# A six-phase decoder: step lists per engine, full-height scores, and cross outputs gathered in PSUM

### What is the reference?

```python
x = _layernorm(x + self_attn(x))            # 16 heads of 16, causal
x = _layernorm(x + cross_attn(x, ctx, pos)) # 32 heads of 8, axial rotation of q and k, 128 context rows
x = _layernorm(x + lora_ffn(x))             # top 2 of 8 experts, hidden 1024, gelu
x = _layernorm(x + latent_attn(x))          # 16 heads; latent q 128, latent kv 64, rotated part 64, causal
x = _layernorm(x + cross_attn(x, ctx, pos)) # other weights
x = _layernorm(x + bit_ffn(x))              # silu(gate) * val, weights rounded to -1, 0, 1
# every attention: softmax(q k^T * scale) v, then an output projection
```

### What was edited?

- Each engine has a step list of its own (ORDERS), written out, in place of its share of one schedule. PT is listed by half group.
- Scores of self and cross attention: the matmul takes all 128 rows of `qkT` and of a `kdiag` block. There is one block for each group (40 in all in place of 20), with masks of twice the columns.
- `shifted` goes; the subtraction writes `probs`, and the exponential works in place.
- In cross attention three groups share a turn. `v_cross` has, for each head, 27 columns of which 9 are used and the rest zero; the slice of 32 starts at another offset for each slot, and the three matmuls add up in one PSUM bank. The copy, the second transpose and the normalisation come once a turn: 3 for each sequence in place of 8.
- In the latent phase the matmul that made the swapped halves of the rotated part goes; VectorE reads the halves across rows from the first result.

```diff
-def order_of(phases):
-    units = [(ph, s) for ph in phases for s in range(NB)]
-    for u, line in [(0, START)] + list(enumerate(SCHEDULE)):
...
+def walk(engine, phases, steps):
+    for unit, name in steps_of(engine):
+        ph, s = phases[unit // NB], unit % NB
+        word = name.rstrip("0123456789")
...
@@ PE: Q, latent queries
-                    for j in range(HG):
-                        mm = pe.matmul(back[64:128, j * T:(j + 1) * T], w_cat[:, HG * g + j, 96:160], qcT[:, s, :],
-                                       start=True, stop=True)
-                    mm.then_inc(sem["qswap_ps"], 1)
@@ PE: S
-                        rows = slice(g % 2 * 64, g % 2 * 64 + 64)
-                        keys = kdiag[rows, s, HG * (g // 2):HG * (g // 2 + 1), :]
-                        mm = pe.matmul(sbank[:, :], qkT[rows, s, g * 2 // ph.groups, :],
-                                       keys.rearrange("p h t -> p (h t)"), start=not ph.causal, stop=True)
+                        mm = pe.matmul(sbank[:, :], qkT[:, s, g * 2 // ph.groups, :],
+                                       kdiag[:, s, HG * g:HG * (g + 1), :].rearrange("p h t -> p (h t)"),
+                                       start=not ph.causal, stop=True)
@@ PE: PV and PO
+                    turn, slot = divmod(g, ph.together)
+                    own = pv_bank[(ph.turns * s + turn) % 2]
...
+                            at = HEAD_0 + HEAD_W * h - SLOT_W * slot
+                            mm = pe.matmul(own[OVW * j:OVW * (j + 1), 0:T],
+                                           v_cross[:, s, at:at + OVW], probsT[:, g % 2, j, :],
+                                           start=(slot == 0), stop=(g == ph.groups_of(turn)[-1]),
+                                           skip_group_check=True)
...
-                def PO(s, g, ph=ph):
+                def PO(s, turn, ph=ph):
@@ DVE: rotation of the latent queries
-                    dve.wait_ge(sem["qswap_ps"], ph.at("qswap_ps", s, g))
-                    V.tensor_tensor(rope_b[64:128, g % 2, :, :], back[64:128, :].rearrange("p (h t) -> p h t", h=HG),
-                                    bc(sinT, 1, HG), ALU.mult).then_inc(sem["q_read"], 1)
+                    for to, source in ((64, 96), (96, 64)):
+                        V.tensor_tensor(rope_b[to:to + 32, g % 2, :, :],
+                                        front[source:source + 32, :].rearrange("p (h t) -> p h t", h=HG),
+                                        bc(sin_q[to:to + 32, :], 1, HG), ALU.mult).then_inc(sem["q_read"], 1)
@@ DVE: M
-                    V.tensor_tensor(shifted[:, g % 2, :, :], s_bank[g % 2][:, :].rearrange("p (h t) -> p h t", h=HG),
+                    V.tensor_tensor(probs[:, g % 2, :, :], s_bank[g % 2][:, :].rearrange("p (h t) -> p h t", h=HG),
@@ POOL: masked keys, now one step for each group
-                    for g in range(ph.groups // 2):
-                        chunk = g * 4 // ph.groups
-                        mask = self_mask[:, :] if ph.kind == "self" else cross_mask[:, g % 2 * HG:(g % 2 + 1) * HG]
-                        P.tensor_tensor(kdiag[:, s, HG * g:HG * (g + 1), :], bc(qkT[:, s, 2 + chunk, :], 1, HG),
-                                        bc(mask, 2, T), ALU.mult).then_inc(sem["k_diag"], 1)
+                    chunk, k = divmod(g, ph.groups // 2)
+                    mask = (self_mask if ph.kind == "self" else cross_mask)[:, k * HG:(k + 1) * HG]
+                    P.tensor_tensor(kdiag[:, s, HG * g:HG * (g + 1), :], bc(qkT[:, s, 2 + chunk, :], 1, HG),
+                                    bc(mask, 2, T), ALU.mult).then_inc(sem["k_diag"], 1)
```

More of the change, by code:

```diff
@@ L41 @@
 CROSS_H, CROSS_D = 32, 8
+CROSS_SLOTS = 3
+SLOT_W = CROSS_D + 1
+HEAD_W = CROSS_SLOTS * SLOT_W
+HEAD_0 = HEAD_W - SLOT_W
 LAT_H, KVR = 16, 64
@@ L57, in __init__ @@
         self.groups = heads // HG
+        self.together = CROSS_SLOTS if kind == "cross" else 1
+        self.turns = -(-self.groups // self.together)
         self.layer = index // 3
@@ L65, in signals, with groups_of @@
             self.totals[name] = self.base[name] + NB * per
+    def groups_of(self, turn):
+        return range(self.together * turn, min(self.together * (turn + 1), self.groups))
     def at(self, name, s, k=None):
@@ L71, in at, with steps_of @@
         return self.base[name] + per * s + (per if k is None else k + 1)
-START = ("warm0 xT warm1 qk qkT angles v S0 R0 M0 sines >xT X0 S1 R1 M1 >qk")
-SCHEDULE = [
[11 rows of a table removed]
-    ">spread",
[16 rows of a table removed]
-]
-def order_of(phases):
-    units = [(ph, s) for ph in phases for s in range(NB)]
-    order = []
-    for u, line in [(0, START)] + list(enumerate(SCHEDULE)):
[L135 to L149, removed]
+UNITS = "abcdefghijkl"
+ORDERS = {
[19 rows of a table added]
+        "l.y"),
+    "ACT": (
[15 rows of a table added]
+    "DVE": (
[6 rows of a table added]
+        "d.aggr d.var d.xn e.W1 e.zT e.D0 f.ru0 e.D1 e.A f.ru1 f.ru2 f.ru3 f.ru4 e.y e.stats e.aggr e.var f.wsum "
[10 rows of a table added]
+        "l.hscale1 k.y l.round0 l.round1 k.stats k.aggr k.var k.xn l.y l.stats l.aggr l.var l.xn"),
+    "POOL": (
[4 rows of a table added]
+        "j.K7 i.var k.residual j.var l.residual k.var l.var b.qk a.qk"),
+}
+def steps_of(engine):
+    return [(UNITS.index(token[0]), token[2:]) for token in ORDERS[engine].split()]
+def walk(engine, phases, steps):
+    for unit, name in steps_of(engine):
+        ph, s = phases[unit // NB], unit % NB
+        word = name.rstrip("0123456789")
+        if name == word:
+            steps[ph.index][word](s)
+        else:
+            steps[ph.index][word](s, int(name[len(word):]))
 def bc(ap, axis, n):
@@ L175, in build_decoder @@
             ph.signals(xT_ps=1, xT_sb=1, s_ps=G, row_max=G, s_sub=G, p_exp=G, pT_ps=2 * G, pT_sb=2 * G, pv_ps=G,
-                       rec=G, o_norm=G, oT_ps=rounds, oT_sb=rounds)
+                       rec=ph.turns, o_norm=ph.turns, oT_ps=rounds, oT_sb=rounds)
         if ph.kind in ("self", "cross"):
-            ph.signals(v_ps=1, v_sb=1, ov_sb=G, po_ps=G, qk_ps=1, qk_sb=1, qkT_ps=1, qkT_sb=1, k_diag=G // 2)
+            ph.signals(v_ps=1, v_sb=1, ov_sb=ph.turns, po_ps=ph.turns, qk_ps=1, qk_sb=1, qkT_ps=1, qkT_sb=1, k_diag=G)
         if ph.kind == "cross":
@@ L199, in front_read, with v_of @@
         return [(sem[name], before.at(name, t)) for name in FRONT_READ[before.kind]]
+    def v_of(s):
+        heads = v_cross[:, s, HEAD_0:HEAD_0 + HEAD_W * (CROSS_H - 1) + OVW]
+        return heads[:, 0:HEAD_W * CROSS_H].rearrange("p (h c) -> p h c", h=CROSS_H)
     def x_ready(ph, s):
@@ L218, in build_decoder @@
         causal = sb("causal", [128, HG, T], BF16)
-        self_mask = sb("self_mask", [128, HG])
-        cross_mask = sb("cross_mask", [128, 2 * HG])
+        self_mask = sb("self_mask", [128, 2 * HG])
+        cross_mask = sb("cross_mask", [128, 4 * HG])
         lat_cos = sb("lat_cos", [T, 2 * 32])
@@ L276, in build_decoder @@
                           for i in range(2)]
-        cosT, sinT = [sb(name, [128, T])[64:128, :] for name in ("lat_cosT", "lat_sinT")]
+        cos_q, sin_q = [sb(name, [128, T]) for name in ("lat_cosT", "lat_sinT")]
+        cosT, sinT = cos_q[64:128, :], sin_q[64:128, :]
         logit = sb("logit", [T, NB, E])
@@ L321, in build_decoder @@
             w[name] = sb("w_" + name, [128] + shape[1:])[0:shape[0]]
-        w_cat = sb("w_cat", [QR, LAT_H, 160])
+        w_cat = sb("w_cat", [QR, LAT_H, 128])
         w_vo = sb("w_vo", [128, LAT_H // 2, D])
@@ L356, in build_decoder @@
         wabs, wsum, wsum_ps = semaphore("wabs"), semaphore("wsum"), semaphore("wsum_ps")
-        FILLS = 11
+        FILLS = 10
         N_CONST = len(CONST_TILES)
@@ L361, in build_decoder @@
                        for p in range(6)]
-        weight_count = [16 * len(names) for names in weight_dmas]
+        weight_count = [16 * (len(names) + (p == 3)) for p, names in enumerate(weight_dmas)]
         block = ctx.enter_context(nc.Block())
@@ L553, in S, with PT @@
                     else:
-                        rows = slice(g % 2 * 64, g % 2 * 64 + 64)
-                        keys = kdiag[rows, s, HG * (g // 2):HG * (g // 2 + 1), :]
-                        mm = pe.matmul(sbank[:, :], qkT[rows, s, g * 2 // ph.groups, :],
-                                       keys.rearrange("p h t -> p (h t)"), start=not ph.causal, stop=True)
+                        mm = pe.matmul(sbank[:, :], qkT[:, s, g * 2 // ph.groups, :],
+                                       kdiag[:, s, HG * g:HG * (g + 1), :].rearrange("p h t -> p (h t)"),
+                                       start=not ph.causal, stop=True)
                     mm.then_inc(sem["s_ps"], 1)
-                def PT(s, g, ph=ph):
+                def PT(s, k, ph=ph):
+                    g, half = divmod(k, 2)
                     pe.wait_ge(sem["p_exp"], ph.at("p_exp", s, g))
[L562 to L565, removed]
```

(120 more changed lines are left out.)

55 lines of the change are left out of this document (22 added, 33 removed), and 81 rows, old and new, of tables (ORDERS, SCHEDULE).

### What does the profiler show before the change?

The page is one execution under the profiler, slowest core; times in us unless marked ns, Lnnn a source line. Parts: engine busy times, 40 slices in busy tenths (PEclk is TensorE's granted clock), DMA queues, the critical chain, the costliest instruction groups (busy, mean ns, idle before and its releaser), DMA issues.

```text
span 258.8 us, 4321 instructions; the slowest of 8 cores (254.4 to 258.8 us)
## 1 busy us (share of the span) xinstructions
PE 226.4 (87%) x1448; PEld 146.2 (57%) x1448; DVE 174.7 (68%) x452; ACT 121.7 (47%) x289; POOL 65.8 (25%) x89
## 2 busy tenths in 40 slices
PE   7669999999999998978899879989999999975562
PEld 7224445465644547957788778978656445442131
DVE  0193667568666872684388756788796886778983
ACT  2044455446465675477333135242354466564350
POOL 3040407316200000240365032357313700011001
PEclk9795999999999999999999999999999999999767
DMA  4789999200040008500000000000003100000001
GB/s 96 193 196 333 327 303 255 84 3 0 0 165 0 4 0 280 210 0 0 3 1 4 0 0 3 0 0 3 0 0 127 61 0 3 0 0 3 1 0 41
DMA packets 9365, 17.43 MB, mean 67 GB/s; under 512 B 4256, under 2 KB 6560, under 8 KB 8320
## 3 DMA queue, kind: packets, MB, share of 16 engines
q1 hardware_dynamic: 9344, 17.16, 21.4%
HBM read 16.89 MB, written 0.26 MB: 66 GB/s over the span
## 4 chain that ended last, share of the span: by engine, by line
PE 65%; DVE 15%; issue 7%; ACT 4%; POOL 4%; DMA 2%; SPq 0%; POOLq 0%; DVEq 0%; ACTq 0%
PE bank L556 15%; PE bank L565 8%; PE bank L589 6%; PE bank L729 3%; PE bank L634 3%; PE bank L521 3%; PE bank L525 3%; PE bank L464 3%; PE bank L596 3%; DMA w_self<-in_self_qkv 2%; PE bank L694 2%; POOL kdiag L1358 2%; PE bank L652 2%; PE bank L584 1%; PE bank L647 1%
## 5 line engine op out<-in xcount | busy, mean ns | idle before, releaser
L1059 DVE TENSOR_REDUCE row_max<-bank 128x4 f32<-128x512 f32 x48 | 33.0, 688 | 18.9 <-PE bank L556 17.5
L556 PE MATMUL bank<-kdiag,qkT 64*128 64x512 f32 x80 | 44.7, 652 | 0.3 <-issue 0.2
L842 ACT ACTIVATE probs<-shifted 128x512 f32<-128x512 f32 x48 | 30.3, 632 | 24.7 <-DVE shifted L1067 24.2
L1067 DVE TENSOR_TENSOR shifted<-bank,row_max 128x512 f32<-128x512 f32 x48 | 33.2, 691 | 4.2
L851 ACT COPY probsT<-bank 128x256 f32<-128x256 f32 x96 | 30.6, 370 | 7.0 <-PE bank L565 6.2
L1373 POOL TENSOR_TENSOR rs<-var,minus_half 128x1 f32<-128x1 f32 x12 | 6.6, 547 | 98.4 <-DVE var L1127 98.4
L565 PE MATMUL bank<-ident,probs 128*128 128x128 f32 x192 | 31.1, 285 | 0.0
L565 PEld LDWEIGHTS bank<-ident,probs 128*128 128x128 f32 x192 | 21.5, 143 | 8.5 <-issue 7.2
L859 ACT COPY ov_sb<-bank 128x128 f32<-128x128 f32 x40 | 10.6, 266 | 20.3 <-PE bank L589 19.5
L1358 POOL TENSOR_TENSOR kdiag<-qkT,cross_mask 128x512 f32<-128x512 f32 x16 | 17.2, 1105 | 3.1 <-ACT qkT L810 3.1
L589 PE MATMUL bank<-probsT,v_cross 128*32 128x128 f32 x256 | 15.3, 284 | 2.0 <-ACT probsT L851 1.7
(11 more groups left out here) (205 smaller groups left out, 430.2 us busy)
## 6 DMA issues: line engine op xcount, KB each, us to landing
raw<-in_lat_o SPq DMA_DIRECT2D x1, 2048.0 KB, 19.0
w_lora_w<-in_lora_w SPq DMA_DIRECT2D x1, 1280.0 KB, 20.8
raw<-in_lat_kv SPq DMA_DIRECT2D x1, 1024.0 KB, 9.5
w_lora_w<-in_lat_q SPq DMA_DIRECT2D x1, 1024.0 KB, 12.4
w_lora_w<-in_lora_w SPq DMA_DIRECT2D x1, 1024.0 KB, 4.8
raw<-in_bit_gate SPq DMA_DIRECT2D x1, 1024.0 KB, 7.2
raw<-in_bit_val SPq DMA_DIRECT2D x1, 1024.0 KB, 9.7
raw<-in_bit_out SPq DMA_DIRECT2D x1, 1024.0 KB, 12.0
```

The lines of the kernel that those rows point to most:

```text
L556: mm = pe.matmul(sbank[:, :], qkT[rows, s, g * 2 // ph.groups, :], keys.rearrange("p h t -> p (h t)"), start=not ph.causal, stop=True)
L842: nc.scalar.activation(probs[:, g % 2, :, :], shifted[:, g % 2, :, :], ACT.Exp, scale=float(ph.scale)).then_inc(sem["p_exp"], 1)
L1059: V.tensor_reduce(row_max[:, g % 2, :], s_bank[g % 2][:, :].rearrange("p (h t) -> p h t", h=HG), AX_X, ALU.max).then_inc(sem["row_max"], 1)
L1067: V.tensor_tensor(shifted[:, g % 2, :, :], s_bank[g % 2][:, :].rearrange("p (h t) -> p h t", h=HG), bc(row_max[:, g % 2, :], 2, T), ALU.su ...
```

### What were the times without the change?

| quantity | value |
|---|---|
| time, median of 3 (lowest, highest) | 262.73 us (261.81, 273.62) |
| the profiled execution's own time | 260.89 us |
| its slowest core's span | 258.8 us |
| TensorE matmuls (PE), busy | 226.4 us, 87% |
| VectorE (DVE), busy | 174.7 us, 68% |
| ScalarE (ACT), busy | 121.7 us, 47% |
| GpSimd (POOL), busy | 65.8 us, 25% |
| chain that ended last | PE 65%, DVE 15%, issue 7%, ACT 4%, POOL 4%, DMA 2% |

### Faster or slower?

Change in run time: -5.2%.

The changed kernel takes 248.5 us (247.56 and 249.39 us), a ratio to the kernel before, 262.1 us on the same terms, of 0.948 with a 95% interval of 0.939 to 0.957. That is 13.7 us less, and clearly faster.

A forecast was written before the change was run, and what follows sets the result against it. The prediction took TensorE to bound the kernel except in the tail. From 262.7 us it took 8.7 (rotation), 6.1 (transposes), 4 (scores) and 5 (step lists), and added 4 (GpSimd): 242.9, predicted as 243 us, range 234 to 254 us.

The forecast's parts named there:

- TensorE's bound, and that its work comes off in full: Before 235 us: TensorE, busy 226.4 of 258.8 us, bounds the kernel; time taken from it comes off nearly in full.
- the rotation's matmuls: TensorE's matmuls of the swapped rotation go: 8.7 us less.
- 20 transposes: Cross attention: 20 of 40 output transposes go from TensorE, at 0.303 us each, 6.1 us less.
- Scores over 128 rows: Attention scores: a 128-row score may let the next weight load go ahead, about 0.1 us each of 40, 4 us.
- the charge of 4 us: GpSimd's extra masks, 20 us more work, can hold back a sequence's first scores and slow VectorE: 4 us added.
- the rival that they would hold each cross sequence's scores back by some 4 us: Cross sequences: GpSimd's longer mask row delays scores some 4 us; part of the 268 us slow case, chance 0.05.
- Step lists: Lists per engine fill part of TensorE's 32 us idle; 5 us less outside the start and the tail.
- the tail: 235 to 259 us: TensorE works only 10.68 of 24.00 us, VectorE 18.12; this stretch should stay.
- The wait that their order did not foresee: New step lists meet unforeseen waits; with delayed cross scores this gives back all gains, at about 268 us.
- the slow rival: Cross scores delayed some 4 us by masks, plus unforeseen list waits: about 268 us; slower by over 2%, chance 0.05.

### Why was the prediction right in its outcome and wrong in most of its terms?

The forecast was 243 us, between 234 and 254 us, and faster with a chance of 0.88; the changed kernel took 248.5 us. The direction and the range hold. The sum does not, term by term: five of its terms were off by a factor of two or more, or in sign, a stall was not seen, and the errors went both ways. That the time fell into the range is so in part luck: step lists worth some 16 us more than was counted against a wait of some 13 us that no term of the sum held.

**Main cause of the outcome.** Three things make up the 13.7 us. The step lists, one list of steps for each engine, are worth 21.1 us: with the same other parts the kernel took 256.1 us in the common schedule and 235.0 us with the lists, once one wait in them was moved. The scores over 128 rows are worth 8.5 us alone: the kernel before with only these changed took 252.8 us (ratio 0.968). And one wait in VectorE's list takes some 13 us back: with it at the place where its weights are needed the kernel took 235.0 us in place of 248.5 (13.5 us, or 12.9 by the ratios to the kernel before). The other parts together cost a little in that schedule: all parts in the common schedule gave 5.5 us (ratio 0.979), less than the scores alone. By the ratios 5.5 + 21.1 - 12.9 is the 13.7 us. What the lists would be worth without the other parts was not run, and part of their 21.1 us is a cost of these parts that they avoid.

**TensorE's bound, and that its work comes off in full: wrong as a rule.** The prediction took 8.7 us for the rotation's matmuls and 6.1 us for 20 transposes, because TensorE was busy nearly all the time. With the rotation alone changed the kernel was 2.8 us slower (ratio 1.011), though TensorE had less to do: the next latent queries' matmuls wait until VectorE has read the ones before, these reads went from 1.4 to 2.1 us, and TensorE, with nothing left to do beside them, stood up to 2.55 us there. The 22 us of 25 in which TensorE was busy hid that its next step hung on VectorE. Gathering three groups' outputs before they are transposed (20 transposes and 20 copies fewer) gave 1.2 us in the common schedule, with overlapping intervals (0.979 and 0.983), against 6.1 us. There the price was wrong: it was the mean duration of a transpose, 0.303 us, times 20, but the records of TensorE's matmuls overlap. With 20 transposes fewer its busy time fell by 0.7 us, though their own records came to 5.6 us. Within the lists neither part was measured by itself, so what they are worth there is open.

**Scores over 128 rows: right mechanism, half the size.** The prediction said that a weight load behind a 64-row score cannot go ahead and that 128 rows may free it, at 0.1 us each, 4 us in all. The next matmul came 1.05 us after a 64-row score and 0.86 us after a 128-row score, so 0.19 us each, and the kernel gained 8.5 us. The Trainium skill, page TensorEngine Tiling (Array Packing), section Tiling Modes, Key Properties, says that changing the tiling mode drains TensorE; by that rule the load behind a 64-row score waits for the end of the score, and the trace agrees (load 1.05 us after the start with 64 rows, 0.43 us with 128).

**GpSimd's additional 20 us of masks: the charge of 4 us was not due.** They are there (65.8 to 85.7 us busy), and the run that had them and the 128-row scores alone was still 8.5 us faster, more than the 7.6 us that 0.19 us at each of 40 scores make. So the rival that they would hold each cross sequence's scores back by some 4 us fell.

**Step lists: sized at 5 us, worth 21.1 us.** The prediction named the tail as the only stretch with an idle TensorE and counted 5 us outside it and the start, but in the expert phase alone TensorE was busy only 37.8 of 43.3 us. In the expert and latent phases the lists save 15.5 us: TensorE's idle time there falls by 8.9 us, and some of its work moves into other phases. With all parts in the common schedule TensorE waited 7.4 us for VectorE's reads of the latent queries and the granted clock of the expert phase was 0.93; with the lists it was 1.2 us and 1.00. Nor is the gain idle time alone: with the same instructions TensorE's busy time over the kernel falls from 208.3 to 197.9 us and VectorE's from 176.1 to 164.2. How the 21.1 us divide among these, and which engine's list does most, was not separated.

**The wait that their order did not foresee: named only in the slow rival.** The prediction saw that new lists could meet such waits and priced them, with late masks, at the whole gain. Here it is one: a step that does nothing on VectorE but wait for the second cross attention's four weight transfers stands in the middle of self attention. VectorE stops for 10.5 us, TensorE runs dry, and behind the hole its granted clock is 0.50 of full from 49 to 60 us. Of the 14.3 us that the two traces differ by at the end of self attention, 9.4 are the stall and 4.9 the low clock. The Trainium skill, page TensorE: Matmul & The Clock Gate, Part 1: The HAM clock gate, says that the array idles into half rate and needs a stretch of work to come back; the trace agrees, with 1.2 GHz behind the hole and full clock in the same work without it.

**In place and halved transposes.** The prediction gave them nothing, and the kernel before with the exponential in place took the same time (0.999). The transposes by half group were not run by themselves.

### What carries over to other kernels?

When steps are moved in an engine's list, move the waits by what they guard: a step that only waits for data costs nothing where the data is used, and here cost some 13 of 248.5 us where it is not. A list made by reordering should be read against the times at which each transfer lands. Busy time taken from the fullest engine is worth its length only where that engine's next step waits for itself; if another engine's read releases it, price the change by that read. A mean duration is not the price of an instruction whose record overlaps its neighbours'. And in this kernel a matmul over part of the rows among instructions that use all rows cost more than one over all rows with the same columns.

### What did the runs show of the hardware?

- A 512-column float32 matmul over 64 rows between 128-row work holds TensorE for 1.05 us, one over 128 rows for 0.86 us.
- Taking 20 of 40 transposes away took 5.6 us of their own records off the trace, 0.7 us off TensorE's busy time and 1.2 us off the kernel.
- Ten microseconds without matmuls cost 4.9 us more behind them: the granted clock was 0.67 on average in the hole's 12 us and 0.50 in the next 11, though TensorE was busy 10.2 us of those.
- A VectorE read of 32 rows by 512 columns takes as long (0.69 us) as one of 64 or 128 rows, so a read split by rows costs one full read more.
